# Deformable convolution behind a code search: where thirty row gathers are issued, and the order of the work behind them

### Which function is being tuned?

```python
x = x + _L0_conv_ref(_gn(x), ...)                    # guided dynamic branches
x = x + _L1_conv_ref(_gn(x), codebook)               # idx = argmin(|z|^2 + |c|^2 - 2 z c); z + (codebook[idx] - z)
x = x + _L2_conv_ref(_gn(x), Wk, bk)                 # depthwise 3x3, kernels from the pooled image
x = x + _L3_conv_ref(_gn(x), ...)                    # below

offset1 = conv3x3(x, off1_w, off1_b)                 # 18 offsets a pixel
out = deform_conv(x, offset1, dw1)                   # 9 taps, each 4 corners gathered and weighted, then a matmul
out = jax.nn.relu(group_norm(out, gn1_s, gn1_b))
offset2 = conv3x3(out, off2_w, off2_b)
out = deform_conv(out, offset2, dw2)
out = jax.nn.relu(group_norm(out, gn2_s, gn2_b))
```

### What was edited?

Tiles 0, 1, 2 and the first three gathers of tile 3 (30 in all) are issued before the wait for the last score; before, tiles 0 and 1 (18). Tile 1 gets no slot: it lies in four quads of `xt`, one behind tile 0 in `region_early` and four in `y1`, and is weighted in three operations. The other tiles go to slot (T - 1) mod 5. The offset convolution, positions, indices and weights of chunk 1 of image 0 move from `first_job` into score chunk n = 8. In `first_job` TensorE turns the codes of the last chunk before tile 3; VectorE and TensorE take tile 4 before the depthwise norm of image 1; tiles 5 and 6 lie between its taps, and no tile between `norm(1)` and job 1's preparation.

```diff
--- before.py
+++ after.py
@@ -955,12 +955,29 @@
         xc = tools.sb(ctx, "x_chunk", [P, CH])
 
         gathered = TAPS * QUAD
+        t0, t1 = carve(region_code[:, 2 * gathered:], [3 * P] * 2)
+        tap1, y1 = carve(region_max[:, gathered:], [TAPS * P, HW])
+        y1_quads = y1[:, 0:4 * QUAD]
         quads = [r[:, at:at + gathered].rearrange("p (k q) -> p k q", k=TAPS) for r, at in (
             (region_early, 0), (region_code, 0), (region_code, gathered), (region_max, 0), (region_late, 0))]
         SLOTS = len(quads)
-        t0, t1 = carve(region_code[:, 2 * gathered:], [3 * P] * 2)
+        early_quads = (xt[:, 0:4 * QUAD], region_early[:, gathered:gathered + QUAD], y1_quads)
+
+        def slot(T):
+
+            return 0 if T == 0 else (T - 1) % SLOTS
+
+        def quad(T, k):
+
+            if T != 1:
+                return quads[slot(T)][:, k, :]
+            at = 0 if k < 4 else 4 if k == 4 else 5
+            return early_quads[(k > 3) + (k > 4)][:, (k - at) * QUAD:(k - at + 1) * QUAD]
+
+        def quads_of(T):
+
+            return 16 * TAPS * (1 if T < 2 else (T - 1) // SLOTS + 1)
         tap0, t2 = carve(runs, [TAPS * P, 3 * P])
-        tap1, y1 = carve(region_max[:, gathered:], [TAPS * P, HW])
         turned_x = [t0, t1, t2]
         w_tap = [v.rearrange("p (t o) -> p t o", t=TAPS) for v in (tap0, tap1)]
         y = [y0[:], y1]
...
@@ -1153,13 +1172,14 @@
                                    start=t < OFF_PARTS, stop=t + OFF_PARTS >= TAPS)
                 mm.then_inc(conv_done, 1)
 
-            def lead_conv():
+            def lead_conv(r):
 
                 pe.wait_ge(loaded, 16 * len(loads))
                 pe.wait_ge(relued, 2)
                 pe.wait_ge(x_saved, 1 + NCH)
-                pe.wait_ge(off_saved, 1)
-                offset_conv(0, 0, off_lead)
+                pe.wait_ge(off_saved, 1 + r)
+                pe.wait_ge(pos_ready, 1 + r)
+                offset_conv(0, r, off_lead)
 
             def prepare(j, r, part):
                 C = chunk_no(j, r)
@@ -1193,10 +1213,11 @@
                 for c, when in enumerate(((1, 0, 12), (1, 1, 1), (1, 1, 3), (1, 1, 5), (1, 1, 7), (1, 1, 12))):
                     if at == when:
                         turn_x(c)
-                if at == (1, 1, 15):
-                    lead_conv()
-                if at == (1, 2, 4):
-                    prepare(0, 0, "turn")
+                for r, conv_at, turn_at in ((0, (1, 1, 15), (1, 2, 4)), (1, (2, 0, 3), (2, 0, 14))):
+                    if at == conv_at:
+                        lead_conv(r)
+                    if at == turn_at:
+                        prepare(0, r, "turn")
 
             def step(n, s):
                 S = n * STEPS + s
@@ -1230,12 +1251,14 @@
             def tile(j, r, u):
                 T = tile_no(j, r, u)
                 pe.wait_ge(weighted, T + 1)
+                if T == 1:
+                    pe.wait_ge(early_weighted, 2)
                 for g in range(3):
                     pe.wait_ge(turn_saved, 3 * T + g + 1)
                     for k in range(3):
                         for c in range(CORNERS):
                             mm = pe.matmul(tps[g][:, k * P:(k + 1) * P],
-                                           quads[T % SLOTS][:, 3 * g + k, c * P:(c + 1) * P], ident,
+                                           quad(T, 3 * g + k)[:, c * P:(c + 1) * P], ident,
                                            start=c == 0, stop=c == CORNERS - 1, is_transpose=True)
                     mm.then_inc(turn_done, 1)
                 pe.wait_ge(y_saved, T + 1)
@@ -1254,21 +1277,21 @@
                 turn_z(NPX)
                 pe.wait_ge(dve_took, BY_DVE * NPX * STEPS)
                 pe.wait_ge(kept, 2 * NPX * STEPS)
-                for q in range(1, NCH):
+                for q in range(2, NCH - 1):
                     prepare(0, q, "conv")
-                    if q > 1:
-                        tile(0, (q - 2) // TPC, (q - 2) % TPC)
-                    if q < NCH - 1:
-                        prepare(0, q, "turn")
+                    tile(0, 0, q - 2)
+                    prepare(0, q, "turn")
+                prepare(0, NCH - 1, "conv")
                 turn_zq(NPX)
+                tile(0, 1, 0)
+                tile(0, 1, 1)
                 pe.wait_ge(delta_ready, 1 + NPX)
                 depthwise.pe_norm(pe, 1, dps)
                 prepare(0, NCH - 1, "turn")
                 depthwise.pe_kernels(pe, 1, dps)
-                tile(0, 1, 1)
                 tile(0, 1, 2)
+                tile(0, 2, 0)
                 norm(1)
-                tile(0, 2, 0)
                 prepare(1, 0, "x")
                 prepare(1, 0, "conv")
                 for q in range(NCH):
@@ -1356,6 +1379,8 @@
                     act.wait_ge(loaded, 16 * len(loads))
                 if at == (1, 2, False):
                     save_offsets(0, 0, off_lead)
+                if at == (2, 0, True):
+                    save_offsets(0, 1, off_lead)
 
             def step(n, s):
                 S = n * STEPS + s
@@ -1416,7 +1441,6 @@
                 for h in range(2):
                     keep(NPX * STEPS - 1, h)
                 keep_z(NPX)
-                prepare(0, 1, "conv")
                 prepare(0, 2, "conv")
                 sum_products(NPX, 0)
                 sum_products(NPX, 1)
@@ -1595,6 +1619,12 @@
                     place(0, 0, 1)
                 if at == (1, 2, 12):
                     weigh(0, 0, 1)
+                if at == (2, 1, 3):
+                    prepare(0, 1, "turn")
+                if at == (2, 1, 7):
+                    place(0, 1, 1)
+                if at == (2, 1, 14):
+                    weigh(0, 1, 1)
 
             parts = {(0, 12): (find, 0), (0, 14): (place_block, 0), (1, 2): (find, 1), (1, 4): (place_block, 1),
                      (1, 6): (find, 2), (1, 8): (place_block, 2), (1, 10): (find, 3), (1, 12): (place_block, 3),
@@ -1646,10 +1676,19 @@
                     if T:
                         dve.wait_ge(weighted, T)
                     dve.tensor_copy(wps, weights[j % B][:, r * (TPC * n):(r + 1) * (TPC * n)]).then_inc(wps_ready, 1)
-                q4 = quads[T % SLOTS].rearrange("p k (j c) -> p (k j) c", c=P)
-                dve.wait_ge(quads_in[T % SLOTS], 16 * TAPS * (T // SLOTS + 1))
+                dve.wait_ge(early_in if T == 1 else quads_in[slot(T)], quads_of(T))
                 dve.wait_ge(wps_ready, chunk_no(j, r) + 1)
-                dve.tensor_tensor(q4, bc(wps[:, u * n:(u + 1) * n], P), q4, ALU.mult).then_inc(weighted, 1)
+                if T != 1:
+                    q4 = quads[slot(T)].rearrange("p k (j c) -> p (k j) c", c=P)
+                    dve.tensor_tensor(q4, bc(wps[:, u * n:(u + 1) * n], P), q4, ALU.mult).then_inc(weighted, 1)
+                    return
+                at = u * n
+                for i, part in enumerate(early_quads):
+                    q4 = part.rearrange("p (j c) -> p j c", c=P)
+                    m = part.shape[-1] // P
+                    dve.tensor_tensor(q4, bc(wps[:, at:at + m], P), q4, ALU.mult)\
+                        .then_inc(weighted if i == 2 else early_weighted, 1)
+                    at += m
 
             def first_job():
 
@@ -1660,31 +1699,30 @@
                 tile(0, 0, 0)
                 multiply(NPX, 0)
                 multiply(NPX, 1)
-                locate(1)
+                locate(2)
                 tile(0, 0, 1)
                 choose(NPX, 0)
                 choose(NPX, 1)
                 multiply(NPX, 2)
                 multiply(NPX, 3)
-                locate(2)
                 tile(0, 0, 2)
                 choose(NPX, 2)
                 choose(NPX, 3)
                 locate(3)
                 tile(0, 1, 0)
-                locate(4)
                 subtract_z(NPX)
                 add(NPX)
+                locate(4)
+                tile(0, 1, 1)
                 depthwise.norm.dve_moments(dve, x[:, 1, :])
                 depthwise.dve_norm(dve, 1, dps)
                 locate(5)
                 depthwise.dve_kernels(dve, 1, dps)
                 for t in range(TAPS):
                     if t in (3, 6):
-                        tile(0, 1, t // 3)
+                        tile(0, t // 3, 2 if t == 3 else 0)
                     depthwise.tap(dve, 1, t)
                 norm(1)
-                tile(0, 2, 0)
                 for q in range(NCH):
                     tile(0, (7 + q) // TPC, (7 + q) % TPC)
                     prepare(1, q, "turn")
@@ -1748,58 +1786,72 @@
             def step(n, s):
                 if not n:
                     return
-                if n == NPX - 1 and s == 0:
-                    apart.wait_ge(stored, stored_by(0))
-                    apart.wait_ge(ends_stored, 16 * 2 * JOBS)
-                    rows(0)
+                last = n == NPX - 1
+                if last and s == 0:
+                    rows(1, range(5))
                 if s == 1:
```

(47 more changed lines are left out.)

### What did one profiled run look like?

One profiled execution on the slowest core, in us unless ns is written; L12 is line 12 of the kernel. 1 busy time (PEld: TensorE's weight loads), 2 busy tenths in 40 slices (PEclk: granted clock), 3 DMA queues, 4 the chain that ended last, 5 costly groups with the idle time before them and its releaser, 6 DMA issues.

```text
span 1703.1 us, 22917 instructions
## 1 busy us (share of the span) xinstructions
PE 1319.8 (77%) x7856; PEld 925.9 (54%) x7898; DVE 1162.7 (68%) x1512; ACT 415.8 (24%) x1287; POOL 1000.0 (59%) x981
## 2 busy tenths in 40 slices
PE   5888999488998888679865686987677867776775
PEld 2354555244444444334454565966676666676765
DVE  4667678679999999998997635744455445554444
ACT  2241000212334432343431221322112212121111
POOL 4256578222344442325577777777777777777772
PEclk9889999789999999989986787998887989877887
DMA  4041000011111211143365688788777878777773
GB/s 151 25 161 39 2 0 0 0 45 38 45 32 57 57 52 30 32 118 102 113 198 161 194 267 248 210 248 241 235 228 210 262 234 247 208 238 211 211 210 109
DMA packets 111112, 232.84 MB, mean 137 GB/s; under 512 B 14676, under 2 KB 60500, under 8 KB 110748
## 3 DMA queue, kind: packets, MB, share of 16 engines
q0 software_dynamic: 58176, 191.30, 38.2%
q1 hardware_dynamic: 52828, 40.17, 7.5%
HBM read 205.15 MB, written 26.26 MB: 136 GB/s over the span
## 4 chain that ended last, share of the span: by engine, by line
POOL 34%; PE 19%; issue 17%; DVE 7%; ACT 1%; DMA 1%; another core or an unknown queue 0%; POOLq 0%; DVEq 0%; ACTq 0%
POOL code_region L1784 14%; POOL late_region L1784 7%; POOL early_region L1784 6%; POOL max_region L1784 6%; PE score L1217 5%; PE score L1218 5%; PE score L1216 5%; DVE max_region L1617 3%; PE turn_ps L1122 1%; PE score L1237 1%; DVE x L267 1%; DVE block_id L1470 1%; DVE code_region L1652 1%; ACT late_region L1299 1%; DVE best L1465 1%
## 5 line engine op out<-in xcount | busy, mean ns | idle before, releaser
L1617 DVE SCALAR_TENSOR_TENSOR max_region<-score,nc,max_region 128x512 f32<-128x512 f32 x504 | 347.5, 740 | 36.0 <-PE score L1218 33.4
L1784 POOL DMA_INDIRECT code_region<-corners,lead_region x261 | 262.6, 1006 | 79.5 <-issue 78.9
L1652 DVE TENSOR_TENSOR code_region<-score,code_region 128x4608 f32<-128x4608 f32 x29 | 143.6, 4956 | 114.1 <-DMA code_region<-corners,lead_region 113.8
L675 POOL TENSOR_TENSOR prod_acc<-prod_acc,prod_pool 128x752 f32<-128x752 f32 (+8 forms) x112 | 149.1, 1331 | 106.4 <-DVE prod_pool L648 99.0
L1237 PE MATMUL score<-ident,code_region 128*128 128x128 f32 x1044 | 154.4, 320 | 58.3 <-DVE code_region L1652 58.3
L1237 PEld LDWEIGHTS score<-ident,code_region 128*128 128x128 f32 x1044 | 148.4, 169 | 64.6 <-DVE code_region L1652 64.0
L1410 ACT COPY code_region<-score 128x384 f32<-128x384 f32 x144 | 68.7, 479 | 377.2 <-PE score L1237 377.2
L1784 POOL DMA_INDIRECT early_region<-corners,lead_region x135 | 127.7, 946 | 41.0 <-issue 40.5
L1784 POOL DMA_INDIRECT max_region<-corners,lead_region x126 | 120.5, 957 | 38.3 <-issue 38.3
L1784 POOL DMA_INDIRECT late_region<-corners,lead_region x126 | 119.3, 947 | 39.6 <-issue 38.1
L1715 POOL DMA_INDIRECT late_region<-code_rows,block_id x36 | 38.2, 1060 | 161.3 <-DVE block_id L1470 105.6
(11 more groups left out here) (200 smaller groups left out, 2567.1 us busy)
## 6 DMA issues: line engine op xcount, KB each, us to landing
corners<-lead_region SPq DMA_DIRECT2D x72, 192.0 KB
corners<-lead_region SPq DMA_DIRECT2D x8, 576.0 KB
code_region<-corners,lead_region POOLq DMA_INDIRECT x261, 3.8
code_rows<-codes_n SPq DMA_DIRECT2D x8, 516.0 KB, 4.3
codes_t<-in_codes_t SPq DMA_DIRECT2D x8, 512.0 KB, 3.6
codes_n<-in_codes SPq DMA_DIRECT2D x8, 512.0 KB, 4.6
x<-in_x SPq DMA_DIRECT2D x2, 1152.0 KB, 6.6
out<-x SPq DMA_DIRECT2D x4, 576.0 KB, 3.5
```

Source lines behind the costliest of these rows:

```text
L675: pool.tensor_tensor(to, to, v, ALU.add).then_inc(pooled, 1)
L1617: dve.scalar_tensor_tensor(r, score[SLOT[k]][:], nc2[:, m:m + 1], r, ALU.add, ALU.max).then_inc(dve_took, 1)
L1652: dve.tensor_tensor(q4, bc(wps[:, u * n:(u + 1) * n], P), q4, ALU.mult).then_inc(weighted, 1)
L1784: pool.indirect_dma_start(quads[T % SLOTS][:, k, :], None, table[j].rearrange("n s c -> n (s c)"), bass.IndirectOffsetOnAxis(index[j % B][ ...
```

### How fast was the old version?

| | |
|---|---|
| median of three runs | 1701.12 us |
| the profiled execution's own time, its span | 1705.15 us, 1703.1 us |
| PE, DVE, ACT, POOL busy | 77%, 68%, 24%, 59% |
| gathers L1784, 648 in all, POOL busy | 262.6 + 127.7 + 120.5 + 119.3 us |
| chain that ended last, by engine | POOL 34%, PE 19%, issue 17%, DVE 7% |
| 795 to 846 us: PE, DVE, ACT, POOL busy | 45.60, 47.80, 19.48, 31.98 us |
| 846 to 905 us | 41.61, 49.13, 19.59, 43.76 us |
| 905 to 955 us | 23.97, 45.41, 6.14, 41.39 us |
| 955 to 1067 us | 81.22, 55.18, 24.92, 84.56 us |

### Did it help?

Run time went up by 1.4%.

The changed kernel takes 1728.35 us (median of 8 runs, 1725.39 to 1733.51); the kernel before, timed beside it, 1705.22 us. The ratio is 1.0141, 95% interval [1.0124, 1.0158]: slower by about 24 us (23.1 by the medians). The profiled execution took 1727.6 us, its span is 1725.8 us.

What follows compares the result with a forecast made beforehand. POOL's gather stream was taken to set the end, with tile 18's first gather waiting for tile 13 and job 1's indices. That gather moves 9 us later: 1701 + 9 = 1710 us; predicted 1709 us, range 1694 to 1720.

Steps and rivals of the forecast that it cites:

- the search of the last chunk: Between the last chunk's subtraction, near 860 us, and its codes' addition to image 1, about 918 us: taken at 58 us.
- 2 us of slack: At tile 18's first gather, 1066.8 us: it came with only 2 us to spare after tile 13's turn.
- The gathers set the end, back to back at 1.25 us, from 841 us on: POOL from 841 us to the end: gathers of 1.25 us each (0.95 busy, 0.30 issue) set the kernel's end.
- Some 9 us of idle time can be filled: POOL's waits inside the last score chunk: gathers can fill some 9 us, the ceiling of the gain.
- The last fetch of chunk 8 ends near 856 us and the subtraction comes near 860, all for seventeen gathers: Last score chunk: seventeen gathers (21 us) less 9 us filled; fetch ends some 15 us later, VectorE's subtraction waits for it.
- The last codes are added near 918 us: End of the last chunk's search: codes added to image 1 at about 918 us instead of 903.9.
- Location 4 and tile 4 ahead of the norm cost 8 us, tile 6 gives 8 back: Around image 1's depthwise layer: 8 us lost before the norm, 8 us won before job 1's preparation.
- Tile 13 is weighted 8 to 15 us late: Ahead of tile 18: tile 13 weighted 8 to 15 us later than 1053.0 us, turned at 1072 to 1079.
- The way to the other side: POOL's refinement keeps pace, image 1's slip is absorbed, full 9 us kept: 1692 us; faster by over 0.5%: chance 0.16.

### Why was the prediction wrong?

It said slower, with 1709 us and a range up to 1720; measured were 1728.35 us. The direction was right, and so was the way by which a delay of the search reaches tile 18. Two terms of the sum were not: the search of the last chunk, taken at 58 us, took 68.1, and the convolution and location moved into the last score chunk were put at nothing. About 4 us of the miss are no step of it: it started from 1701.12 us, and the kernel before took 1705.22 us when timed beside the change.

**The main cause.** The first gather of tile 18, behind which everything runs as before, needs tile 13 turned and the indices of job 1, and both hang on a chain that begins in the search: the codes of chunk 8, the codes of the last chunk, their addition to image 1, its depthwise layer, the preparation of job 1. Before, the branch through the depthwise layer had 2 us of slack (tile 13 turned at 1064.9 us, first gather of tile 18 at 1066.77), and the addition of the codes had none: POOL waited 1.50 us for it at 905.39 us and for nothing behind that. The change made the chain 25 us longer, and the gather came at 1090.66 us. Two parts of the change did this. The second offset convolution and the location of chunk 1, put into the last score chunk, cost about 12.6 us by themselves (1718.98 us with POOL's and all other orders put back; 1703.87 us, the same as before, once these two were put back as well). By the profile 7 us of this arose inside the chunk and 6 behind it, where VectorE stood 6.74 us for the next location's offsets. The thirty early gathers, added to the first of these two kernels, moved the first gather of tile 18 by another 10 us (287.1 to 297.3 us, counted from the subtraction of chunk 7; 273.7 before). These shares hold for this order of adding; the gathers without the convolution and location were not run. Where tiles lie costs nothing.

**The gathers set the end, back to back at 1.25 us, from 841 us on.** Right behind tile 18: from its first gather to the end it was 636.3 us before and 635.1 after. Not quite right ahead of it: at 905.39 us POOL waited for the added codes, so that link had no slack to lose.

**Some 9 us of idle time can be filled.** Half of that was filled: between the first gather of tile 0 and the last fetch of chunk 8, POOL's stands of over 0.6 us add up to 13.7 us before and 9.1 after. It bought nothing, since POOL later stood 14.4 us ahead of tile 6 and 18.1 us in all ahead of tiles 14 to 18.

**The last fetch of chunk 8 ends near 856 us and the subtraction comes near 860, all for seventeen gathers.** Right in time (857.8 and 860.4 us), and in the changed kernel the sum holds: seventeen gathers of 1.25 us less 4.6 us filled are 16.7 us, and counted from the subtraction of chunk 7 the fetch came 16.8 us later. Left out was that the convolution and location delay the chunk too: without any early gather the subtraction was still 7.0 to 8.8 us late. With POOL's order alone put back VectorE was busy for 54.35 us of the 59.2 between the subtractions of chunks 7 and 8, where it had been 47.40 of 50.4 us, and TensorE for 50.40 against 45.76 us, at a granted clock of 0.94 against 1.00. In the changed kernel VectorE was busy for only 50.45 of the 66.3 us, so this second delay most likely lies hidden behind the gathers; no run shows that by itself.

**The last codes are added near 918 us.** This is the term that failed: 928.5 us. The forecast carried over the 58 to 60 us that the last search took before; it took 68.1. It overlooked that VectorE had location 1 to do behind tile 0, whose offsets lay ready, and now has location 2, whose offsets TensorE turns only behind tile 0. VectorE stood 5.86 us for them, tile 1 was weighted at 891.67 us, turned at 902.7, and POOL, with tile 6 (which needs tile 1 turned) now placed ahead of the last fetches, stood 14.43 us. With that one turn moved ahead of tile 0 VectorE no longer stood for it, POOL's stand fell to 6.07 us, the last search took 60.4 us and the kernel 1717.07 us.

**Location 4 and tile 4 ahead of the norm cost 8 us, tile 6 gives 8 back.** Nearly right: they took 7.7 us, and the norm stood 4.67 us, before 0.80, for TensorE, which had tile 4 to turn first, so that the way to the first tap grew by 10.8 us; 8.2 us came back by the first offsets of job 1 and 3.3 more by tile 18. With the old order of these engines and the early gathers kept, the kernel took 1725.17 us, and tile 18 came as late (+23.9 us).

**Tile 13 is weighted 8 to 15 us late.** It was 25.4 us late. Of the 14 us by which that misses the middle of the forecast, 10.5 arose at the added codes and 3.4 behind them. The middle itself did not follow from the terms: 14 us late at the codes, with 8 us lost and 8 won behind them, is 14 and not 11.5; less 2 us of slack that gives some 1713 us.

**The way to the other side** (POOL's refinement keeps its pace) did not come about: the last fetch of chunk 8 came 17 us later. Nor did it help to give the refinement its place back behind the last score alone: with the fetches of the last codes put ahead of tile 6, they were issued 9 us sooner, two of them then waited over 6 us each for their choice of code, and the kernel took 1729.92 us.

### What carries over to other kernels?

An engine whose stream sets the end later on is not for that reason the one to feed first: ask what the next stage's first item waits for, and how much slack that chain has. Here it was 2 us on one branch and none on the other, while the work pulled forward went in front of the very chain. When an item is moved forward between engines that work in order, look at the item that takes its old place: its input may stand behind something that the old one's did not. And when a change has several parts, put all of them back and add them one at a time: putting back POOL's order alone gave back 10 to 11 us (1717.91 us), adding the early gathers to the kernel with the other parts put back cost 15 (1718.98 to 1734.05 us).

### What did the runs show of the hardware?

**VectorE and GpSimd hold each other up.** Two `tensor_scalar` operations of a location on VectorE (128x54, and 128x27 to integers) took 0.18 us each in the changed kernel, but 1.47 and 2.18 us in the run with POOL's order alone put back, where they began inside a multiplication on GpSimd (the engine that the profile calls POOL); both ended as that multiplication did (813.09 against 813.05 us, 815.98 against 815.95). In the Trainium skill, SBUF — State Buffer, section "Who interferes with whom", a `tensor_scalar` on VectorE can need the port pair that it shares with GpSimd, and whoever comes second waits for the whole instruction of the other; the trace agrees.

**The other way round, a gather's issue on GpSimd waits for a depthwise tap of VectorE.** Both inputs of a tap are in SBUF. The gathers that began inside one took 2.34 to 3.34 us instead of 0.95, in all kernels; in the changed one:

```profile
950.86 0.95 POOL L1834 DMA_INDIRECT code_region<-corners,lead_region  x1 [0.30 <-issue]
952.11 2.63 POOL L1834 DMA_INDIRECT code_region<-corners,lead_region  x1 [0.30 <-issue]
955.05 2.35 POOL L1834 DMA_INDIRECT code_region<-corners,lead_region  x1 [0.30 <-issue]
957.70 2.35 POOL L1834 DMA_INDIRECT code_region<-corners,lead_region  x1 [0.30 <-issue]
960.36 0.94 POOL L1834 DMA_INDIRECT code_region<-corners,lead_region  x1 [0.30 <-issue]
```

The nine gathers that met a tap in the changed kernel took 22.5 us together, 14.0 us more than at 0.95 each; the taps kept their 2.6 us. The three long ones above end 0.81 to 0.82 us behind the ends of their taps. Two gathers of the kernel before that ran beside a `tensor_tensor` with both inputs in SBUF took 1.51 and 1.56 us. The same section of the Trainium skill infers that a `tensor_tensor`, with two SBUF inputs, does not keep GpSimd from generating descriptors; here the measurement decides, and these gathers were held up.

**TensorE's clock fell while it stood.** In the changed kernel TensorE stood 5.99 us ahead of tile 1; in that time its granted clock went from 1.00 to 0.50 (from 2.4 to 1.2 GHz), and the first sixteen turns of the tile took 3.67 us. With the offsets' turn moved ahead of tile 0 it stood 0.62 us, the clock stayed at 1.00, and the same turns took 1.97 us.

**A gather stream has small differences of pace.** From the first gather of tile 18 to the last gather of the kernel it took 606.7 to 612.9 us in the ten profiles. The pause between two gathers between 1140 and 1600 us was 0.305 us in the mean in all of them; the gathers themselves took 0.947 to 0.960 us. That is up to 6 us, as much as some of the effects looked for. What sets it was not found.
